# Unread wide 16-bit products on TensorE in two expert fronts and a small attention head

**Profiler page.** The page is one execution under the profiler, slowest core; times in us unless marked ns, Lnnn a source line. Parts: engine busy times, 40 slices in busy tenths (PEclk is TensorE's granted clock), DMA queues, the critical chain, the costliest instruction groups (busy, mean ns, idle before and its releaser), DMA issues. The chain is left out here.

```text
span 5501.3 us, 66203 instructions
## 1 busy us (share of the span) xinstructions
PE 3950.9 (72%) x17366; PEld 2873.0 (52%) x17366; DVE 3264.1 (59%) x6978; ACT 2807.7 (51%) x6255; POOL 3099.2 (56%) x3135
## 2 busy tenths in 40 slices
PE   7999665659847788166487887778884954666776
PEld 5666444448735555022265446756663853333466
DVE  7555566656566777799636873366664116555543
ACT  5888433323346777466344542356661224777533
POOL 3777677724547776377414763357773224777334
PEclk9999778759968888699797998877775986777788
DMA  5555633357644444455503325734444214767357
GB/s 143 175 174 173 125 105 105 105 134 209 178 114 121 121 116 94 114 165 163 140 1 71 61 37 172 193 104 112 112 112 103 95 52 138 211 209 212 71 170 235
DMA packets 442551, 720.98 MB, mean 131 GB/s; under 512 B 150695, under 2 KB 322521, under 8 KB 437660
## 3 DMA queue, kind: packets, MB, share of 16 engines
q1 hardware_dynamic: 299057, 374.14, 24.3%
q0 software_dynamic: 139600, 337.72, 22.9%
q10 hardware_dynamic: 3530, 4.89, 0.3%
HBM read 565.71 MB, written 153.73 MB: 131 GB/s over the span
## 5 line engine op out<-in xcount | busy, mean ns | idle before, releaser
L670 PE MATMUL ps<-msg,same 128*125 128x256 f32 (+1 forms) x2496 | 949.6, 535 | 516.9 <-DMA msg<-rel_rows,src_rel 222.1
L670 PEld LDWEIGHTS ps<-msg,same 128*125 128x125 f32 x2496 | 583.8, 255 | 809.5 <-DVE msg L803 265.1
L288 POOL DMA_INDIRECT rec<-rec,slot_i x391 | 380.1, 972 | 214.2 <-issue 166.7
L643 POOL DMA_INDIRECT msg<-d_lin,src_i x416 | 393.3, 945 | 182.8 <-issue 97.5
L927 POOL DMA_INDIRECT msg<-d_gat,src_i x416 | 404.8, 973 | 135.6 <-issue 91.8
L643 POOL DMA_INDIRECT msg<-rel_rows,src_rel x416 | 397.7, 956 | 137.1 <-issue 80.4
L643 POOL DMA_INDIRECT msg<-d_gat,src_i x416 | 393.6, 946 | 133.6 <-issue 96.0
L2788 PE MATMUL ps_y<-pr,ident 128*128 128x447 f32 (+1 forms) x448 | 211.7, 600 | 236.1 <-DVE pr L2870 236.1
L313 PE MATMUL ps_f<-w,hs 128*128 128x256 f32 x1568 | 367.0, 388 | 8.5 <-DVE hs L457 8.2
L1976 ACT ACTIVATE hid<-ps_h,w 128x128 f32<-128x128 f32 x572 | 209.8, 368 | 317.6 <-PE ps_h L1927 292.6
L313 PEld LDWEIGHTS ps_f<-w,hs 128*128 128x128 f32 x1568 | 293.0, 192 | 105.4 <-issue 50.3
(11 more groups left out here) (632 smaller groups left out, 10056.1 us busy)
## 6 DMA issues: line engine op xcount, KB each, us to landing
w<-in_L_ffn_packed SPq DMA_DIRECT2D x170, 514.0 KB, 4.0
fil<-rec SPq DMA_DIRECT2D x104, 512.0 KB, 4.2
rows<-bc_d SPq DMA_DIRECT2D x96, 447.0 KB, 3.8
rel_rows<-row SPq DMA_DIRECT2D x25, 896.0 KB
got<-answered SPq DMA_DIRECT2D x30, 560.0 KB
ahead<-in_L_ffn_packed SPq DMA_DIRECT2D x8, 2052.0 KB
lo_rows<-ffn_lo_r SPq DMA_DIRECT2D x32, 500.0 KB
msg<-d_gat,src_i POOLq DMA_INDIRECT x832, 2.8
```

The source lines that it names most:

```text
L288: nc.gpsimd.indirect_dma_start(k.rec, bass.IndirectOffsetOnAxis(slot_i[0:some_rows, c:c + 1], 0), rec[0:some_rows, g % R, j, :], None).the ...
L643: nc.gpsimd.indirect_dma_start(msg[:, g % R, j, :], None, table, bass.IndirectOffsetOnAxis(idx[:, n:n + 1], 0)).then_inc(*msg_in[g % R].se ...
L670: nc.tensor.matmul(ps[:, j, 0:width], same[:, g % 2, j, :], msg[:, g % R, j, 0:width], start=True, stop=True).then_inc(mm, 1)
```

**Starting point.**

- time, median of 3: 5515.52 us (5507.08 to 5515.72)
- the profiled execution, its time and its span: 5503.01 us, 5501.3 us
- mean granted TensorE clock: 0.829
- TensorE busy: 3950.9 us, 72%
- VectorE busy: 3264.1 us, 59%
- ScalarE busy: 2807.7 us, 51%
- GpSimd busy: 3099.2 us, 56%

**Computes.**

```python
# first expert layer: 16 experts, two chosen; third: 8 experts, one chosen
xn = _layernorm(x)
logits = xn @ gate_w + gate_b          # 3125 x 256 @ 256 x 16, or 256 x 8
# second expert layer: its router is a graph attention
h = (x_flat @ W_gat).reshape(M, HEADS, NUM_EXPERTS)      # 256 x 16
a_src = (h * att_src).sum(-1)
a_dst = (h * att_dst).sum(-1)
```

**Change tried.**

`front` without a router issues 18 products of a 104-row, 128-column 16-bit identity with a 512-column 16-bit tile ahead of its first transposes, and one more in each tile; they go to a PSUM tile of their own, `ps_w`. `head`, where it is given `tgt` (the small one), issues 24 with 256 columns ahead and two in each tile, into the unused half of the product's own PSUM bank. None of them waits for or signals anything, and nobody reads them.

```diff
@@ front
-        ps_t, ps = s.ps("ps_t", [128, 4, 512]), s.ps("ps", [P, 512])
+        ps_t, ps, ps_w = s.ps("ps_t", [128, 4, 512]), s.ps("ps", [P, 512]), s.ps("ps_w", [128, 512])
...
+                def busy():
+                    nc.tensor.matmul(ps_w[:], k.ident_b[0:NGB, :], k.low[:].rearrange("c q p -> c (q p)"), start=True, stop=True)
+
+                for _ in range(0 if router else 18):
+                    busy()
                 turn(0)
                 turn(1)
                 pe.wait_ge(w_in, loads)
                 for t in range(NT):
                     if t + 2 < NT:
                         turn(t + 2)
+                    if not router:
+                        busy()
@@ head
+                def busy(t):
+                    nc.tensor.matmul(ps[0:P, t % 4, 256:512], k.ident_b[0:NGB, 0:P], k.low[:, 0:2, :].rearrange("c q p -> c (q p)"), start=True, stop=True)
+
+                narrow = tgt is not None
+                for i in range(24 if narrow else 0):
+                    busy(i)
                 turn(0)
                 pe.wait_ge(w_in, loads)
                 if heads:
                     pe.wait_ge(wa_done, 2)
                 for t in range(NT):
+                    if narrow:
+                        busy(t)
+                        busy(t)
                     if t + 1 < NT:
                         turn(t + 1)
                     product(t)
```

**After the run.** The edit hardly moved the run time (+0.32%).

| | before | changed |
|---|---|---|
| time, median of 10 runs each | 5512.53 us (5506.23 to 5515.72) | 5528.53 us (5523.29 to 5536.18) |
| ratio, 95% interval | 1 | 1.0032 (1.0022 to 1.0042) |
| the profiled execution, its time and its span | 5503.01 us, 5501.3 us | 5547.4 us, 5545.6 us |
| mean granted TensorE clock | 0.829 | 0.825 |
| TensorE busy | 3950.9 us | 4017.6 us |

A forecast was written before the change was run, and what follows sets the result against it. TensorE at its lower clock was taken to bound the three changed stages; savings of 7 to 8, 6 to 7 and 6 to 8 us, nearly all kept, gave 20 us and 5495 us, between 5482 and 5522.

The forecast's parts named there:

- What bounds the stages: In the three changed stages TensorE ends the tile loop, at the lower clock of 1.2 GHz; stages behind start when these end.
- The cost of a tile at the full clock, and what it would save: Changed tiles cost about 0.85 us, like the router's; saves 7 to 8 us (first front), 6 to 7 (head), 6 to 8 (second).
- I expect the burst and the products to lift the clock to 1.00: In the three changed stages, the burst ahead and products per tile raise TensorE's granted clock from 0.50 to 1.00, 2.4 GHz.
- The prediction saw this for the second front: Second expert front: the burst ends long before rows are ready, so the clock must rise anew; saving 6 to 8 us.
- The way to slower: Clock stays low with added products: about 0.4 us more per tile, 10 us per stage, near 5545 us; slower had chance 0.13.
- The row behind it: Profile window cited for the slower case: TensorE busy 5.45 of 8 us with 256-column products, granted 0.50 all through.

The follow-up runs named there:

- The late burst without added products: Changed kernel with its bursts directly ahead of the loops, behind a wait for ten scaled tiles, and no products in the loops: 5510.24 us, 1.0005 of the kernel before.

**Why the prediction was wrong.**

**What bounds the stages was right.** In all three, TensorE ended the tile loop at 1.2 GHz, and the stages behind them start when they end. With the products in the loops alone the kernel lost 28.9 us, and the three stages lost 29.8 us.

**The cost of a tile at the full clock, and what it would save, were right.** The prediction took 0.85 us from the router's front, the unchanged front with four 125-column products per tile. With the burst moved next to the loop, a tile with its added product ran at 2.4 GHz and took 0.82 us. In the one profile of the changed kernel in which the first front ran at 1.00 the stage took 37.0 us in place of 44.3, 7.3 us less, and the prediction had 7 to 8.

**The step that failed is "I expect the burst and the products to lift the clock to 1.00".** It was carried over from the router's front, which rose from 0.50 to 1.00 about 3.5 us after its first transposes in the profile before and 4.7 us after them in the changed one. The changed loops do not rise: in the changed profile TensorE is busy 32 of 32 us and 36 of 36 us at 0.50, and with twice the products still 45 of 45. Neither one nor two added 512-column products per tile, nor the same columns in pieces of 256, lifted a clock that was down.

**The burst raises or keeps the clock, but the loop does not keep it.** The prediction saw this for the second front, where 13.9 us of idle lie between burst and first transposes, and then trusted the loop to raise the clock anew; it was back at 0.50 about 3 us after the burst. In the small head the burst is followed by 0.56 us of idle, two transposes at the full clock and another 1.59 us of idle until the weights' sums are ready; the clock fell 0.1 us into the loop in one profile of the changed kernel, and about 2 us into it, with TensorE busy, in the other. In the first front the burst lifted nothing: in all four profiles with an early burst the clock was at 1.00 already from the stage before, and without a burst it was down again before the loop. There one profile, with 1.29 and 0.43 us of waiting, lost the clock after two tiles, and the other, with 1.29 and 0.80 us, held it to the end. So the short idle times alone do not decide it, and what does stays open. With the burst behind the waits, directly ahead of the loop and with ten tiles ready, the same loops ran at 1.00 in all three stages.

**The main cause** is thus that the added products are paid at 1.2 GHz: a tile takes 1.58 us in place of 1.15 us, 25 tiles lose about 10 us, and the stages lost 9.3, 10.3 and 9.1 us in the changed profile. With the bursts taken out and the products left in, the kernel lost 28.9 us, as much as these three stages together (28.7 us); with the products taken out and the bursts left in, it took the time of before (ratio 1.0000, 0.9990 to 1.0009). The measured median loss is only 16 us. The first front fits that, as a second profile of the same kernel shows it at 1.00 and 7.3 us shorter than before; that it accounts for all of the difference is not shown.

**The way to slower was named rightly and priced near the profile.** It put 10 us on each stage, for a clock that stays low. The stages lost 9.3, 10.3 and 9.1 us in the profile, 5547.4 us; the kernel's median is lower, at 5528.53 us. The row behind it, 0.50 through 8 us with TensorE busy for 5.45 with 256-column products, came out nearer to these loops than the router's front did; a chance of 0.13 was too small for it.

The Trainium skill, "TensorE: Matmul & The Clock Gate", section "The HAM clock gate", says of the clock that "the default state is throttled, and activity releases the throttle". The traces agree for the burst of the second front, which the changed kernel began at 0.50 and ended at 1.00; they don't for the loops, where TensorE busy 36 of 36 us with transposes, narrow products and two 256-column ones stayed at 0.50.

**What to carry to other kernels.**

Work added to raise TensorE's clock must be judged by two questions apart: does it raise the clock from the low level, and does the clock survive until the end of the work that needs it? Look at the granted clock in windows from ahead of the burst to the end of the loop; a burst can look as if it had lifted a clock that was up before it. Profile more than once: the same kernel held the clock in its first front in one profile and lost it in another. Even with the clock won in all three loops, waiting for a place without gaps and the burst there cost more than the tiles gave back (ratio 1.0015). The late burst without added products shortened the first front alone, by 2.2 us in one profile; a kernel with only that was not run.

**What was not expected of the hardware.**

- The same loop can run at either level. The first front's loop without any added product held 1.00 to its end, for about 15 us, behind a late burst, while before the change it was at 0.50 throughout. Of the changed loops and their variants none that was at 0.50 rose again, and some that began at 1.00 fell while TensorE was busy: after two or three tiles in the first front, within two tiles in the small head, after about 14 us in the second front with the late burst alone.
- A dense burst of 24 256-column products, 5.3 us long, directly ahead of the small head's loop was followed by 1.00 with added products in the loop and by 0.50 without them. Ahead of that loop's waits, where the changed kernel has it, it was followed by 1.00 in three profiles and by 0.50 in the fourth, that of twice the products. Why stays open. Whether float32 columns would lift the clock in these loops, where the 16-bit ones did not, wasn't tried.
